# Routing the first expert group inside the last turn of the cross attention, and moving the last cross products into the first expert blocks

**Profile.** How to read it: one execution, slowest core, us unless ns; L and a number is a source line. 1 busy time by engine, 2 the same in 40 slices (tenths; PEclk the granted TensorE clock), 3 DMA queues, 4 the chain that set the end, 5 groups by cost and what they waited for, 6 DMA issues and landing times.

```text
span 1135.9 us, 22563 instructions
## 1 busy us (share of the span) xinstructions
PE 1067.4 (94%) x7032; PEld 926.7 (82%) x7032; DVE 866.4 (76%) x2622; ACT 684.7 (60%) x1285; POOL 749.9 (66%) x811
## 2 busy tenths in 40 slices
PE   4899999999999999999999878887699999999997
PEld 4799999998999999999998766676478787877875
DVE  3788788877788878877887769897476777777776
ACT  3666666666666666666665645554466566666654
POOL 5788778877788778877886424543166566656664
PEclk8999999999999999999999999999799999999999
DMA  8400010010001000000000112121133333343432
GB/s 241 117 1 1 1 29 2 1 29 3 1 2 29 2 1 13 17 1 2 1 1 2 29 29 57 29 55 29 33 119 114 123 115 122 114 123 105 129 114 75
DMA packets 44587, 57.06 MB, mean 50 GB/s; under 512 B 6904, under 2 KB 21184, under 8 KB 44480
## 3 DMA queue, kind: packets, MB, share of 16 engines
q1 hardware_dynamic: 44480, 55.74, 16.6%
HBM read 46.80 MB, written 2.62 MB: 44 GB/s over the span
## 4 chain that ended last, share of the span: by engine, by line
PE 84%; DVE 8%; ACT 2%; issue 2%; POOL 2%; DMA 1%; SPq 0%; DVEq 0%; POOLq 0%; ACTq 0%
PE bank L1808 15%; PE bank L1632 15%; PE bank L1634 14%; PE bank L1633 14%; PE bank L1627 5%; PE bank L1795 4%; PE bank L1781 4%; PE bank L1829 2%; PE bank L1773 2%; DVE hmax L1418 1%; PE bank L1854 1%; POOL gated L895 1%; PE bank L1703 1%; PE bank L1850 1%; PE bank L1867 1%
## 5 line engine op out<-in xcount | busy, mean ns | idle before, releaser
L895 POOL TENSOR_TENSOR gated<-silu,spread 128x512 f32<-128x512 f32 x128 | 165.0, 1292 | 119.3 <-ACT silu L1150 96.2
L747 POOL TENSOR_TENSOR y_lo<-y,y_hi 128x512 fp32r<-128x512 f32 x96 | 122.5, 1276 | 128.0 <-ACT y_hi L951 128.0
L1808 PE MATMUL bank<-w,hid 128*128 128x128 f32 x1536 | 188.7, 277 | 1.2 <-DVE hid L1211 0.6
L1808 PEld LDWEIGHTS bank<-w,hid 128*128 128x128 f32 x1536 | 180.8, 194 | 2.4 <-DVE hid L1211 1.2
L958 ACT ACTIVATE leaky<-bank 128x512 f32<-128x512 f32 x192 | 114.8, 598 | 97.1 <-PE bank L1634 90.0
L1538 DVE TENSOR_TENSOR eh_lo<-bank,eh_hi 128x512 fp32r<-128x512 f32 x136 | 93.5, 687 | 64.9 <-ACT eh_hi L1140 64.2
L1211 DVE TENSOR_TENSOR hid<-bank,leaky 128x512 f32<-128x512 f32 x192 | 129.9, 680 | 3.6 <-ACT leaky L958 3.1
L1140 ACT ACTIVATE eh_hi<-bank 128x512 fp32r<-128x512 f32 x136 | 81.3, 598 | 70.4 <-DVE bank L1583 68.3
L949 ACT ACTIVATE y<-bank,ln_cols 128x512 f32<-128x512 f32 x96 | 75.2, 783 | 77.0 <-PE bank L1627 75.6
L1632 PE MATMUL bank<-y_hi,w_hi 128*128 128x512 f32 x240 | 103.9, 433 | 8.1 <-POOL y_lo L747 4.3
L1150 ACT ACTIVATE silu<-bank 128x512 f32<-128x512 f32 x136 | 81.1, 596 | 39.9 <-PE bank L1634 38.1
(11 more groups left out here) (261 smaller groups left out, 3026.5 us busy)
## 6 DMA issues: line engine op xcount, KB each, us to landing
spread<-comb_rows SPq DMA_DIRECT2D x256, 128.0 KB, 2.9
q_stack<-qp_hi SPq DMA_DIRECT2D x64, 64.0 KB, 2.0
q_stack<-qp_lo SPq DMA_DIRECT2D x32, 64.0 KB, 2.0
out_x<-final SPq DMA_DIRECT2D x7, 256.0 KB, 3.0
w_in<-in_L_attn_w SPq DMA_DIRECT2D x6, 256.0 KB, 2.6
w<-in_L_attn_w SPq DMA_DIRECT2D x6, 256.0 KB, 3.4
X<-in_x SPq DMA_DIRECT2D x3, 256.0 KB, 4.6
ctx_rows<-in_ctx SPq DMA_DIRECT2D x1, 512.0 KB, 10.9
```

The lines of the kernel that those rows point to most:

```text
L747: pool.tensor_tensor(lo[:], y[:], hi[:].bitcast(F32), ALU.subtract).then_inc(s_lo, 1)
L895: pool.tensor_tensor(gated[:, at, :], silu[:, at, :], spread[:, p % SPREADS, :], ALU.mult).then_inc(mx["gated"], 1)
L1808: ins = pe.matmul(res_ps[:, t, :], hid[:, c, t * P:(t + 1) * P], w_2[par(n3)][:, c, :], start=(c == 0), stop=(c == FC - 1))
```

**Old kernel.**

| | before |
|---|---|
| median of 3 runs | 1138.78 us |
| the profiled execution | 1137.68 us |
| its span | 1135.9 us |
| mean granted PE clock | 0.984 |
| PE busy | 1067.4 us (94%) |
| DVE busy | 866.4 us (76%) |
| POOL busy | 749.9 us (66%) |
| ACT busy | 684.7 us (60%) |

**Computes.**

```python
x = _layernorm(x + attn(x, ...))            # 6 layers of linear attention and feed-forward
x = _layernorm(x + xattn(x, ctx, Wq, Wkv, Wc))
x = _layernorm(x + ffn(x, ...))

def xattn(q, kv, Wq, Wkv, Wc):              # 16 heads of 8 features, 64 context rows
    qp = q @ Wq.T
    idx = argmax(qp @ kv.T)                  # each token chooses one context row
    mk, mv = split(kv[idx] @ Wkv.T)
    attn = softmax(qh @ mk.T * scale)        # per head, over the 256 chosen rows
    return (attn @ mv) @ Wc.T

def ffn(x, ...):                            # 32 experts of 64 inner features, one shared expert
    logits = x @ gate_w.T
    scores = sigmoid(logits)
    topk_w, topk_i = _group_topk(scores)     # 4 of 8 groups by their sums, then 8 experts
    combine = one row of 32 weights for each token, topk_w / sum(topk_w)
    out = sum over e: combine[:, e] * ((silu(x @ wg[e].T) * (x @ wu[e].T)) @ wd[e].T)
    return out + (silu(x @ sg.T) * (x @ su.T)) @ sd.T
```

**Change tried.** The rows of the first expert group are copied, transposed and split at the end of turn 7 instead of in turn 8. In turn 8 its router products go in front of the third group of maxima and its sigmoid in front of the exponentials; the first routing step goes between the maxima and their low part, steps 1 and 2 behind that, steps 3 and 4 between the two divisions of group 6. The transposition of the weights goes behind the logits. The projection of group 6 goes behind the first expert block, as does the second half of the weighted sums of group 7; the rest of group 7 goes into blocks 1 and 2. The norm of group 6 stands behind the multiplications of blocks 0 to 2 on POOL, that of group 7 behind those of blocks 4 to 6 (2 to 4 before).

```diff
--- before.py
+++ after.py
@@ -87,8 +87,7 @@
 DOWN_LAG = 3
 
 
-ROUTE_AT = 4
-LAST_AT = 1
+LAST_AT = 2
 OUT_AT = 3
 NORM_AT = 5
 IN_AT = [5, 7, 13]
@@ -876,7 +875,9 @@
                 if (i + 1).real:
                     cross_norm_in(i + 1)
                     cross_ctx(i + 1)
-                if n2.real and not is_group(n2, last_group):
+                if n2.real and n2.reg is None and n2.off >= GROUPS - 2:
+                    return
+                if n2.real:
                     for step in range(3):
                         cross_norm_out(n2, step)
 
@@ -915,8 +916,10 @@
                     for p in range(BLOCKS):
                         if p < EPAIRS:
                             weigh(i, p)
-                        if is_group(i, first_group) and LAST_AT < p <= LAST_AT + 3:
-                            cross_norm_out(last_group, p - LAST_AT - 1)
+                        if is_group(i, first_group) and p < 3:
+                            cross_norm_out(last_group - 1, p)
+                        if is_group(i, first_group) and LAST_AT + 2 <= p < LAST_AT + 5:
+                            cross_norm_out(last_group, p - LAST_AT - 2)
                         if n.real and NORM_AT <= p < NORM_AT + 3:
                             last_norm(n, p - NORM_AT)
                 else:
@@ -1079,9 +1082,8 @@
                     cross_queries_out(i)
                     cross_queries_high(i)
                 if routes_first(i):
-                    expert_rows(first_group)
-                    expert_in_act(first_group, 0)
-                if (i - 2).real:
+                    expert_in_act(first_group, 1)
+                if (i - 2).real and not is_group(i - 2, last_group):
                     cross_sums_out(i - 2, 1)
                 n = i - 1
                 if n.real:
@@ -1094,18 +1096,21 @@
                         if (n - 1).real:
                             act.wait_ge(cx["pv"], (n - 1).done(2))
                         act.activation(prob_t[p % PROBS][:], bank[:, 2 + p % 4, :], ACT.Exp).then_inc(cx["exp"], 1)
-                        if routes_first(i) and p == ROUTE_AT:
-                            expert_in_act(first_group, 1)
                 if is_group(i, first_group + 1):
                     stack_zeros(1)
-                if (i - 2).real and not is_group(i - 2, last_group):
+                if is_group(i, last_group):
+                    expert_rows(first_group)
+                if (i - 2).real and not routes_first(i) and not is_group(i - 2, last_group):
                     cross_xo_out(i - 2)
+                if is_group(i, last_group):
+                    expert_in_act(first_group, 0)
                 if i.real:
                     cross_blocks(i)
                 if n.real:
                     cross_sums_out(n, 0)
                 if routes_first(i):
                     expert_in_act(first_group, 2)
+                    cross_xo_out(i - 2)
 
             def expert_rows(n):
 
@@ -1149,9 +1154,11 @@
                             act.wait_ge(mx["h"], blocks(i, p - 2))
                         act.activation(silu[:, block_slot(i, p), :], gate_ps[:, block_slot(i, p), :], ACT.Silu).then_inc(mx["silu"], 1)
                         if is_group(i, first_group) and p == 0:
-                            cross_xo_out(last_group)
+                            cross_sums_out(last_group, 1)
                         if block_real(i, p - 1):
                             hidden_high(i, p - 1)
+                        if is_group(i, first_group) and p == 1:
+                            cross_xo_out(last_group)
                         if (i + 1).real and p == OUT_AT:
                             expert_rows(i + 1)
                         if (i + 1).real and p in IN_AT:
@@ -1451,6 +1458,8 @@
 
                     dve.wait_ge(cx["hmax"], n1.done(GT))
                     dve.tensor_copy(hmax[:, :, HLOW:HLOW + XH], hmax[:, :, 0:XH]).then_inc(cx["hmax2"], 1)
+                if routes_first(i):
+                    route(first_group, 0)
                 if i.real:
                     cross_find(i)
                 if n1.real:
@@ -1458,22 +1467,28 @@
                     low = hmax_t[HLOW:2 * HLOW, :]
                     dve.tensor_tensor(low, bank[HLOW:2 * HLOW, 1, :], low.bitcast(F32), ALU.subtract).then_inc(cx["hmaxs"], 1)
                 if routes_first(i):
-                    rows_low(first_group)
+                    route(first_group, 1)
+                    route(first_group, 2)
                 if i.real:
                     cross_one_hot(i)
+                if n2.real and not is_group(n2, last_group):
+                    cross_divide(n2, 0)
+                if routes_first(i):
+                    route(first_group, 3)
+                    route(first_group, 4)
                 if n2.real:
-                    cross_divide(n2, 0)
                     cross_divide(n2, 1)
+                if routes_first(i):
+                    cross_divide(n1, 0)
                 if (i + 1).real:
                     cross_stats(i + 1)
                 if i.real:
                     cross_chosen(i)
                     cross_keys_values(i)
+                if is_group(i, last_group):
+                    rows_low(first_group)
                 if n2.real and not is_group(n2, last_group):
                     cross_residual(n2)
-                if routes_first(i):
-                    for step in range(ROUTE_STEPS):
-                        route(first_group, step)
 
             def route(n, step):
 
@@ -1581,7 +1596,7 @@
                         dve.wait_ge(mx["up"], blocks(i, p))
                         scaled_gate = gated if p < EPAIRS else silu
                         dve.tensor_tensor(eh_ps[:, at, :], scaled_gate[:, at, :], up_ps[:, at, :], ALU.mult).then_inc(mx["h"], 1)
-                        if is_group(i, first_group) and p == LAST_AT:
+                        if is_group(i, first_group) and p == LAST_AT + 1:
                             cross_residual(last_group)
                         if n.real and OUT_AT <= p < OUT_AT + 2:
                             last_rows(n, p - OUT_AT)
@@ -1911,19 +1926,17 @@
 
                         pe.wait_ge(cx["key"], n1.done(KEY_STEPS, 4))
                     cross_turn_rows(i)
+                if n2.real and not is_group(n2, last_group):
+                    turn_sums(n2, 0)
                 if routes_first(i):
-
-                    pe.wait_ge(cx["key"], n1.done(KEY_STEPS, 4))
-                    expert_in(first_group, 0)
-                if n2.real:
-                    turn_sums(n2, 0)
+                    expert_in(first_group, 1)
                 if n1.real:
                     log_max(n1, 2)
                 if i.real:
                     cross_queries(i)
                 if n1.real:
                     log_max(n1, 3)
-                if n2.real:
+                if n2.real and not is_group(n2, last_group):
                     weighted(n2, 1)
                 if i.real:
                     cross_scores(i)
@@ -1940,8 +1953,6 @@
                         turn_sums(n2, 1)
                     for p in range(4):
                         logits_t(n1, p, 1)
-                if routes_first(i):
-                    expert_in(first_group, 1)
                 if n1.real:
                     for p in range(4, 6):
                         logits_t(n1, p, 0)
@@ -1953,14 +1964,20 @@
                         logits_t(n1, p, 0)
                         logits_t(n1, p, 1)
                     weighted(n1, 0)
-                if n2.real and not is_group(n2, last_group):
+                if routes_first(i):
+                    expert_in(first_group, 2)
                     turn_xo(n2)
+                    turn_sums(n1, 0)
+                elif n2.real and not is_group(n2, last_group):
+                    turn_xo(n2)
+                    if is_group(i, last_group):
+
+                        pe.wait_ge(cx["key"], i.done(KEY_STEPS, 4))
+                        expert_in(first_group, 0)
 
                     if n1.real:
                         pe.wait_ge(cx["hmaxs"], n1.done())
                     cross_project(n2)
-                if routes_first(i):
-                    expert_in(first_group, 2)
 
             def expert_in(n, stage):
                 hi, lo = xb_hi[n.slot(2)], xb_lo[n.slot(2)]
@@ -2006,14 +2023,22 @@
                         at = block_slot(i, p)
                         if block_real(i, p - 2):
                             pe.wait_ge(mx["silu"], blocks(i, p - 2))
+                        if is_group(i, first_group) and p == 1:
+                            pe.wait_ge(cx["res"], GROUPS - 1)
                         parts(gate_ps[:, at, :], e_gate_hi[:, p, :], e_gate_lo[:, p, :], x_hi, x_lo, True, True).then_inc(mx["gate"], 1)
                         if is_group(i, first_group) and p == 0:
+
+                            pe.wait_ge(cx["exp"], last_group.done(XPAIRS, 5))
+                        if is_group(i, first_group) and p == 1:
```

(3 more changed lines are left out.)

**Effect.** The kernel now needs 1.1% less time.

The kernel after the change takes 1123.93 us, the median of 4 runs (1122.65 to 1124.70), against 1137.62 us for the kernel before (median of 4 runs, 1136.21 to 1138.96). The ratio is 0.9891, with a 95% interval of 0.9868 to 0.9914: 13.7 us or 1.1% less. The profiled execution took 1124.70 us, with a span of 1123.0 us.

What follows compares the result with a forecast made beforehand. Bound by one chain from score through residual, routing and weights to the first weighing, no engine being full. 12 to 13 us freed at the head, 9.8 at DVE's first product, 9.3 at the end: 1129.5 us, range 1126.5 to 1133.5.

Steps and rivals of the forecast that it cites:

- Which chain limits the kernel before: Hand-over to the experts: score, residual of group 6, routing, weights, DRAM round trip, first weighing at 821.53 us bound it.
- The head: Hand-over up to the first weighing: first gate product near 805 us, first weighing near 809; 12 to 13 us come free.
- What is given back: Expert blocks: DVE's first product near 813 us instead of 822.84, behind residual and division, so 9.8 us gained.
- the forecast wait: Expert blocks: DVE's first product waits behind group 6's residual and a division needing block 1's gate product and a transposition.
- From there to the end: Behind DVE's first expert product: PE is nearly full, so the gain reaches the end, 9.3 us off.
- The other side, at 1142 us: Blocks 0 and 1: tight chain and POOL's two 3.3 us norms idle PE for 13 us; slower by over 0.3%: 0.04.

**Why the kernel got faster, and why the prediction was too high.**

**The cause.** Before the change, at the hand-over from the cross attention to the experts, PE waited 7.45 us for the first group's combine weights and 2.75 us for the copied cross output in front of the projection of group 6, because DVE routed only behind that projection and its residual, and because the sigmoid stood between the exponentials with two table loads of 1.28 us. (That the table loads held up the copy is read from the order of the rows; no run moved the sigmoid alone.) Now DVE routes among the maxima's low part and the divisions, with a score that is there at 790.8 instead of 801.8 us, and the weights are transposed at 800.96 instead of 814.57 us. Over nearly equal work PE stands still for 2.84 instead of 13.47 us. The time from the last query stores of turn 7 to the last output store fell by 12.57 us. With the routing alone moved (rows, router products, sigmoid and the five DVE steps) it fell by 11.10 us, with the cross products alone moved by 5.97 us, since both take the residual out of the routing's way. Of the routing's part, the five steps spread among other DVE work instead of standing behind both divisions were worth 2.75 us, and the rows one turn sooner 1.43 us.

**Which chain limits the kernel before: right.** The prediction named the chain score, residual, routing, weights, DRAM trip, first weighing as the limit, and said that the change takes the residual and the projection off it. Both parts run alone agree: the routing alone brought the weights' store 13.63 us closer to the query stores (22.11 us behind them for 35.74), the cross products alone 7.32 us.

**The head: right in kind, somewhat too late.** The prediction had the weights transposed by 803 us, the first gate product near 805 and the first weighing near 809. They came at 800.96 to 801.56, 802.70 and 807.72 us. So the gate product came 2.30 us sooner than forecast: 1.09 us because the routing started at 793.91 and not near 795, 0.60 because it took 6.90 us from start to end (to 800.81) and not 7.5, and 0.61 between there and the gate product. Two parts of the earlier start are known: up to the last query stores this execution ran 0.39 us ahead of that of the kernel before (780.15 for 780.54 us), and the keys of group 7, forecast about 1 us later, came only 0.47 us later behind these stores. The routing was taken as 5.3 us of DVE from before. Put together in one place with the rest of the change, the same five steps took 4.61 us (798.90 to 803.51). Nearly all of that difference is one instruction, the mask: 0.83 us before and 0.18 after. In the trace before, it ended when an operation of POOL did:

```profile
810.57 1.04 POOL L861 TENSOR_TENSOR xres<-xres,cmv 128x512 f32<-128x512 f32 x1
...
810.82 0.83 DVE L1502 TENSOR_SCALAR gmask<-gmarked 128x32 f32<-128x32 f32 x1
```

The Trainium skill, "SBUF — State Buffer", section "Who interferes with whom", says that copies, casts and tensor_scalar can enter a two-port mode of DVE and then wait for the whole instruction of GpSimd that holds the shared pair. These two rows agree with that: 810.82 + 0.83 = 811.65, and POOL's operation ends at 811.61. It was not isolated by a run.

**What is given back: the step that failed.** The prediction said that DVE's first product in the expert blocks, held behind the residual of group 6 and a division that waits for block 1's gate product and a transposition, comes near 813 us, a gain of 9.8 us, and took the final 9.3 us from there. It came at 809.03 us, a gain of 13.81. Before:

```profile
822.84 0.70 DVE L1583 TENSOR_TENSOR bank<-gated,bank 128x512 f32<-128x512 f32 x1 [1.72 <-POOL gated L895]
```

The timeline of the kernel after:

```profile
803.49 0.39 PE L1647 MATMUL bank<-xb_hi,e_up_hi 128*128 128x512 f32 x1
...
808.10 0.62 DVE L1437 TENSOR_TENSOR xo_tok<-bank,den_rec 128x64 f32<-128x64 f32 x4
...
809.03 0.70 DVE L1598 TENSOR_TENSOR bank<-gated,bank 128x512 f32<-128x512 f32 x1 [0.31 <-POOL gated L896]
```

The instructions stand in the order that the prediction gave, but it had the wrong wait end last. With a first weighing near 809 us, which takes 1.28 us, a product at 813 us would have stood 2.7 us behind it, held by the division. Measured, the division was done at 808.72 us and POOL's first weighing at 809.00, so the division held up nothing, and DVE waited for POOL. Nothing of the head was given back there: the first weighing and the first product both came 13.81 us sooner. Of the 3.97 us between 813 and 809.03, 2.30 are the head, where the first gate product was sized too late, and 1.67 the blocks: from the first gate product to DVE's product it took 6.33 us and not 8.

The prediction doesn't say what it took for each instruction of that chain, so how the 1.67 us split stays open. The clock is one part that shows. In the kernel before, the first gate product of three matmuls took 1.40 us (818.24 to 819.64), at a granted clock of 0.53 in its first 1.1 us; after the change it took 0.95 us (802.70 to 803.65) at 1.00. The projection of group 6 took 1.05 us for 1.81, and it and the second half of the group 7 sums together 2.06 us (804.18 to 806.24). With only the cross products moved the granted clock was 0.51 over 6.5 us there, the projection took 1.91 us, and the forecast wait did appear: DVE's first product came 1.35 us after POOL's first weighing was done, when the division ended. So the forecast wait was seen only where PE ran at the lower clock; that the clock alone makes it was not isolated.

**From there to the end: right in kind.** The prediction let the gain reach the end nearly whole, with 0.5 us lost. From the first product on DVE to the last output store, the gain fell from 13.81 to 12.96 us, 0.85 us. The norm that POOL now does between its first weighings was said to fall mostly where POOL would wait: the second weighing started 2.49 us after the first (1.78 before), and the longest wait of PE for DVE's products up to 860 us was 0.6 us (0.3 before).

**The rest of the miss.** The forecast was 1129.5 us and the time is 1123.93, 5.6 us less. 3.3 us are the mis-sized head and give-back (12.57 for 9.3, from the query stores to the last output store). 1.16 us are the starting point, 1138.78 us then and 1137.62 us with one more run. The last 1.1 us are the difference between the gain of the medians, 13.69, and that of the traces, 12.57; a second trace of the same changed kernel was of an execution of 1121.08 us, 3.6 us less than the first, so that is within what the turns ahead of the change move by themselves.

**The other side, at 1142 us**, had PE idle for the whole 13 us in the first blocks, held by the tight chain and by POOL's two norms. PE was busy for 8.79 of 10 us between 800 and 810 us and for 28.99 of 30 us behind it, at full clock. The norm of group 6 did not hold up the first weighing, and the second came 0.71 us later behind the first than before the change. With the projection, residual and norm of group 6 back ahead of the first weighing, it started as that norm ended and came 2.3 us later after the query stores, and the stretch to the last output store was 1.5 us longer. By the median of the whole time (1122.36 us against 1123.93) that kernel was no slower, so what the moved cross products add to the routing is small and shows in one trace only.

**What to carry to other kernels.**

At the hand-over between two phases, look for the one chain that both phases wait for, and start it where its input exists, in pieces between the waits that each engine has anyway; a function that needs its own table on ACT can have both its loads where ACT idles, as here (this was not run alone). When you lay durations behind each other for a new order, take them from a place at the clock that the new order will have, not from the bubble that it removes. To compare variants that differ by a few us, measure between two instructions on either side of the change as well as over the whole kernel, and trace at least one kernel twice to see how far such a stretch repeats.

**What the runs showed of the hardware that was not expected.**

The same changed kernel took 1124.70 and 1121.08 us, and next to none of the difference lies behind the change: the stretch from the last query stores on is 339.32 and 339.14 us. It lies where the attention hands over to the cross turns: between the same two query stores the first execution took 38.28 us (643.58 to 681.86) and the second 34.39 us (644.05 to 678.44). The window there of the first execution:

```profile
640.00:680.00 40.00, 30.42 (x185) 25.19 (x183) 27.08 (x83) 17.34 (x34) 10.89 (x13) 0.88 0.11 27
```

And of the second:

```profile
640.00:680.00 40.00, 31.13 (x217) 24.64 (x216) 29.89 (x89) 19.49 (x38) 12.19 (x14) 0.96 0.12 29
```

At a granted clock of 0.96 PE did 217 matmuls in these 40 us, at 0.88 only 185. With the routing alone moved the clock there was 1.00 and the span 1118.2 us, the shortest of all. So 3.9 us more went with a lower clock at this hand-over, in one execution and not in the other; what decides which of them gets it stays open.

Also not expected: the table load of the sigmoid started at 788.02 us, well before the router's products were done at 790.47, so here the load cost nothing, since ACT would have waited anyway. The Trainium skill, "ScalarE: Activation LUTs", section "What ACT_TABLE_LOAD costs", gives 1283 ns for the load, and the 1.28 us here agree. The page adds a drain of about 1380 ns at a switch, and that does not show here: in the kernel before, the exponential ahead of the load ended at 800.20 us and the sigmoid started at 801.51, 1.31 us later.
